# Smaller opening transfers, earlier gathers and later split units in a field-pair interaction kernel

## The chip, the cores and the metric

The kernel runs on all 8 cores of one Trainium2 chip. Each core takes 128 of the 1024 batch rows and does the same program. The metric is the device time in microseconds (us) of the slowest core.

## The reference, cut to what matters

```python
e = jnp.stack([tbl_0[ids[:, 0]], ..., tbl_39[ids[:, 39]]], axis=1)   # (1024, 40, 128)
# row, col: all 780 pairs i < j of the 40 fields
p = e[:, row, :]
q = e[:, col, :]
z = jnp.einsum('bnd,end,bne->bn', p, kernel, q)    # kernel (128, 780, 128)
h = jnp.concatenate([z, dense_ctx], axis=1)        # 780 + 16 columns
h = jnp.maximum(h @ W_top1 + b_top1, 0.0)          # 512
h = jnp.maximum(h @ W_top2 + b_top2, 0.0)          # 256
y = h @ W_top3
```

For each pair the kernel's 128x128 matrix is applied to one field's vector and the result is dotted with the other's. The kernel tensor is 51 MB; every core reads all of it.

## The kernel before

**Units.** The 780 pairs stand in an order of their own (`ordered_pairs`, L69) and are worked in 195 units of four pairs. A unit's matrices are 128 partitions x 512 columns of float32 (256 KB). The pairs of low fields come first, so the units begin while most fields are not yet there: field 12 is first needed as right-hand field (j) in unit 16, field 22 in unit 57, field 24 in unit 69.

**Per unit.** TensorE (PE) multiplies the transposed field j, `xT`, with the unit's raw matrices (L504) into one of six PSUM banks. VectorE (DVE) multiplies with the fields i, and either sums itself (L407) or leaves the sum to ScalarE (ACT, L381).

**Split units.** The units in `SPLIT_RANGES` (L45) take another way: GpSimd (POOL) makes a high and a low part of the unit's matrices (`parts_of_unit`, L342 and L344) and of field j (`parts_of_fields`, L328 and L331), and PE runs three matmuls of a faster kind (L500 to L502) in place of the one. PE waits ahead of a split unit until the low parts of its field group and of its matrices are there (L493, L494).

**Transfers.** SP loads the matrices in order, by `LOAD_SIZES` (L39): eight transfers of 2 units (512 KB), then 22 of 8 units (2 MB), then three of one. At most two are in flight: transfer l is issued when transfer l-2 has landed (L290, L291). The first transfer of 8 units carries units 16 to 23; the one with units 64 to 71 is number 14. The small weights go out behind the transfer of units 24 to 31 (`SMALL_AT`), W2 and W3 behind that of units 152 to 159 (`W2_AT`).

**Gathers.** Each field's 128 table rows (64 KB) are fetched by an indirect DMA that POOL issues (L320). Fields 0 to 11 go out at once. From field 12 on a gather has a place in POOL's order, `GATHER_EVERY` units after the one before, and may have to wait for a transfer: `GATHERS_AFTER[l]` says how many gathers wait until transfer l has landed (L200, L319). Before, fields 12 to 14 wait for transfer 6, 15 to 17 for transfer 7.

**The order on POOL.** All of POOL's work is one list, sorted by a key in units (L348 to L350), and POOL does it strictly in that order. At an equal key a gather (kind 0) stands ahead of the parts of a field group (kind 1), and these ahead of the parts of a unit (kind 2):

```python
work = sorted([(gathered_before(f), 0, f) for f in range(FIELDS)]
              + [(transposed_before(g) + 1, 1, g) for g in range(len(GROUPS)) if x_is_split(g)]
              + [(u - SPLIT_LEAD, 2, n) for n, u in enumerate(SPLIT_UNITS)])
```

`gathered_before(f)` is `GATHER_EVERY * (f - 10)` for f from 12 on. Fields 22 and 23 are one group; it is transposed ahead of unit 53, so its parts have the key 54.

**The transposes and the end.** PE transposes a gathered field (L453) a few units ahead of its first use, through one bank that ACT empties into `xT` (L367). After the last unit the last block of h is transposed (L460), the first layer ends (L475), and the second (L531) and third (L538) follow, each waiting for DVE or ACT.

Of the kernel before, what the change touches and what calls it, by code (L numbers as in the profile page):

```python
# [28 lines left out]
PART = 128  # L29
# [4 lines left out]
COLS = UNIT * EMBED  # L34
UNITS = PAIRS // UNIT
BLOCKS = -(-IN1 // PART)


LOAD_SIZES = [2] * 8 + [8] * ((UNITS - sum([2] * 8) - 3) // 8) + [1] * 3  # L39
RAW = 48  # L40
IN_FLIGHT = 2

RING = 6

SPLIT_RANGES = ((30, 90, 8), (94, 189, 4))  # L45
SPLITS = 4
SPLIT_LEAD = 9

GATHER_EVERY = 3
MISC_BANK, H1_BANK, Y_BANK = 6, 7, 0  # L50
L2_BANKS = (5, 4)
FIELD_SLOTS = 12


GATHERS_FIRST = 12
GATHERS_AFTER = (0, 0, 0, 0, 0, 0, 3, 3, 3, 3, 3, 2)


FIRST_FIELDS = 8
SMALL_AT, W2_AT = 9, 25  # L60
X_LEADS = {0: 1, 1: 3, 2: 4, 4: 6}
Z_LAG = 10
BLOCK_LAG = 4
# [69 lines left out]
def bank(u):  # L133
    return u % RING
# [5 lines left out]

LOADS = [(sum(LOAD_SIZES[:l]), n) for l, n in enumerate(LOAD_SIZES)]

# [69 lines left out]
def tower(nc, dense_ctx, ids, tables, kernels, W1, b1, W2, b2, W3, y):  # L212
    ctx = ExitStack()
    with ctx:
        def sb(name, shape, dt=F32):
            return ctx.enter_context(nc.sbuf_tensor(name, shape, dt))

        def sem(name):
            return ctx.enter_context(nc.semaphore(name))
# [18 lines left out]
        idx = sb("idx", [PART, FIELDS], I32)  # L238
        ident = sb("ident", [PART, PART])
        ones = sb("ones", [1, PART])  # L240
        psum = ctx.enter_context(nc.psum_tensor("psum", [PART, 8 * COLS], F32))

        ids_loaded = sem("ids_loaded")
# [4 lines left out]
        bias_loaded = sem("bias_loaded")  # L248
        w_loaded = sem("w_loaded")
        ident_ready = sem("ident_ready")  # L250
        misc_filled = sem("misc_filled")
        x_ready = sem("x_ready")
        x_high_ready = sem("x_high_ready")
# [17 lines left out]
        def bank_cols(b, start, stop):  # L271
            return psum[:, b * COLS + start:b * COLS + stop]
# [122 lines left out]
        @block.vector  # L395
        def _(dve):
            def multiply(u):
                i = unit_pairs(u)[0][0]
                dots = bank_cols(bank(u), 0, COLS)
                nc.vector.tensor_tensor(dots, dots, x[:, i:i + UNIT, :].rearrange("p n d -> p (n d)"),  # L400
                                        ALU.mult).then_inc(multiplied, 1)

            def multiply_and_sum(u):
                for n, (i, _) in enumerate(unit_pairs(u)):
                    p = u * UNIT + n
                    dots = bank_cols(bank(u), n * EMBED, (n + 1) * EMBED)
                    last = nc.vector.scalar_tensor_tensor(dots, dots, 1.0, x[:, i, :], ALU.mult, ALU.mult,  # L407
                                                          accum_out=h[:, DENSE + p:DENSE + p + 1])
                last.then_inc(dve_summed, 1)


            dve.wait_ge(gathered[0], 16)
            for u in range(UNITS):
                dve.wait_ge(dots_ready, u + 1)
                if ACT_SUMS[u]:
                    multiply(u)
                else:
                    multiply_and_sum(u)

            dve.wait_ge(h1_in_psum, 1)  # L420
            for o in range(OUT1 // PART):
                nc.vector.tensor_scalar_max(l1T[:, o, :], bank_cols(H1_BANK, o * PART, (o + 1) * PART),
                                            0.0).then_inc(l1_ready, 1)
            dve.wait_ge(bias_loaded, 32)
            for o in range(OUT2 // PART):
                dve.wait_ge(l2_in_psum, o + 1)
                nc.vector.tensor_scalar(l2T[:, o, :], bank_cols(L2_BANKS[o], 0, PART),
                                        bias2[:, o:o + 1], 0.0, ALU.add, ALU.max).then_inc(l2_ready, 1)
            dve.wait_ge(y_in_psum, 1)
            nc.vector.tensor_copy(y_row[:, :], psum[0:1, Y_BANK * COLS:Y_BANK * COLS + PART]).then_inc(y_ready, 1)  # L430

        @block.tensor
        def _(pe):
# [36 lines left out]
            def layer1(q):  # L470
                rows = min(PART, IN1 - q * PART)
                pe.wait_ge(block_ready, q + 1)
                pe.wait_ge(w1_loaded[q], 16)
                for o in range(OUT1 // PART):
                    last = nc.tensor.matmul(bank_cols(H1_BANK, o * PART, (o + 1) * PART),  # L475
                                            w1[0:rows, q, o * PART:(o + 1) * PART], hT[0:rows, q % 2, :],
                                            start=False, stop=q == BLOCKS - 1, skip_group_check=True)
                last.then_inc(block_used if q < BLOCKS - 1 else h1_in_psum, 1)

            def unit(u):  # L480
# [24 lines left out]
                                                start=True, stop=True)  # L505
                last.then_inc(dots_ready, 1)

            pe.wait_ge(ident_ready, 3)
            for u in range(UNITS):
                for m, (before, kind, n) in enumerate(MISC):  # L510
# [9 lines left out]
            for q in range(BLOCKS - 1):  # L520
                if block_before(q) + BLOCK_LAG >= UNITS:
                    layer1(q)
            fill_misc(len(MISC) - 1)
            layer1(BLOCKS - 1)


            pe.wait_ge(w_loaded, 32)
            for k in range(OUT1 // PART):
                pe.wait_ge(l1_ready, k + 1)
                for o in range(OUT2 // PART):  # L530
                    last = nc.tensor.matmul(bank_cols(L2_BANKS[o], 0, PART),  # L531
                                            w2[:, k, o * PART:(o + 1) * PART], l1T[:, k, :],
                                            start=k == 0, stop=k == OUT1 // PART - 1)
                    if k == OUT1 // PART - 1:
                        last.then_inc(l2_in_psum, 1)
            for o in range(OUT2 // PART):
                pe.wait_ge(l2_ready, o + 1)
                last = nc.tensor.matmul(psum[0:1, Y_BANK * COLS:Y_BANK * COLS + PART], w3[:, o:o + 1], l2T[:, o, :],  # L538
                                        start=o == 0, stop=o == OUT2 // PART - 1)
# [41 lines left out]
```

## Time and profile before

| what | us |
|---|---|
| median of 3 runs (209.57 to 211.57) | 211.05 |
| the profiled execution, time | 210.21 |
| its span on the slowest core (core 0) | 208.2 |
| spans of the 8 cores | 202.0 to 208.2 |
| PE busy, share of core 0's span | 186.8 (90%) |
| DVE busy | 161.2 (77%) |
| ACT busy | 141.9 (68%) |
| POOL busy | 111.8 (54%) |

The span runs from the first to the last instruction of a core; the profiled execution's time is 2.0 us more than its longest span. A matmul of float32 stands in the trace as two records. A row of the chain of waits has a start, a length and what the time went to; a row of the timeline has a start, a length, engine, line, operation, shapes and count, and in brackets how long the engine was idle before it and what ended that. In both, "x14" is a count of records.

### The profile page before, as it was taken

The numbers are of one execution on the slowest core, as the hardware profiler recorded it, in microseconds if no ns is written. First come the engines' busy times: TensorE is split into PE (matmuls) and PEld (weight loads), VectorE is DVE, ScalarE is ACT, GpSimd is POOL, SyncE is SP. The second block draws the span as 40 slices with busy tenths as digits, with TensorE's granted clock in tenths as the row PEclk, the third lists the DMA queues.
The fourth block names the chain that finished last, engine by engine and source line by source line (L and its number), as shares of the span: only waits on it lengthen the run. The fifth ranks groups of instructions, "written<-read, shape, count | busy, mean of one in ns | idle before, by whom it ended". The sixth has DMA issues, their size and how long they took to land.

```text
span 208.2 us, 3312 instructions; the slowest of 8 cores (202.0 to 208.2 us)
## 1 busy us (share of the span) xinstructions
PE 186.8 (90%) x606; PEld 102.6 (49%) x606; DVE 161.2 (77%) x776; ACT 141.9 (68%) x937; POOL 111.8 (54%) x133
## 2 busy tenths in 40 slices
PE   0159856999999999999999999999999999999976
PEld 0044413545345554555455555565645555555564
DVE  0008941699875999988999989998899998899951
ACT  2012360597884888977896979959888988788800
POOL 4773460073773888784857765297733696600000
PEclk9999995899999999999999999999999999999987
DMA  5899899999999999999999999999999999410000
GB/s 69 226 250 257 201 291 312 312 323 302 343 323 342 323 324 341 326 312 353 321 331 334 346 331 360 316 324 335 318 346 348 334 344 327 177 52 3 0 0 0
DMA packets 8065, 56.13 MB, mean 270 GB/s; under 512 B 1872, under 2 KB 2385, under 8 KB 5230
## 3 DMA queue, kind: packets, MB, share of 16 engines
q1 hardware_dynamic: 6766, 53.31, 78.4%
q0 software_dynamic: 1280, 2.62, 4.8%
q8 instruction: 5, 0.08, 0.2%
q14 instruction: 14, 0.11, 0.1%
HBM read 55.93 MB, written 0.00 MB: 269 GB/s over the span
## 4 chain that ended last, share of the span: by engine, by line
PE 79%; DMA 13%; issue 3%; ACT 3%; DVE 2%; SPq 0%; DVEq 0%
PE psum L504 60%; DMA k_raw<-kernels 8%; DMA x<-tbl,idx 5%; PE psum L502 4%; PE psum L501 4%; PE psum L500 4%; PE psum L475 3%; ACT psum L381 2%; PE psum L531 2%; PE psum L453 2%; DVE psum L407 1%; PE psum L460 1%; PE psum L467 1%; SPq L292 0%; PE psum L538 0%
## 5 line engine op out<-in xcount | busy, mean ns | idle before, releaser
L504 PE MATMUL psum<-k_raw,xT 128*128 128x512 f32 (+3 forms) x368 | 153.7, 557 | 0.0
L381 ACT ACTIVATE psum<-psum 128x128 f32<-128x128 f32 x452 | 118.4, 262 | 35.3 <-DVE psum L400 34.3
L407 DVE SCALAR_TENSOR_TENSOR psum<-psum,x 128x128 f32<-128x128 f32 x328 | 85.1, 325 | 35.0 <-PE psum L504 16.6
L504 PEld LDWEIGHTS psum<-k_raw,xT 128*128 128x128 f32 x368 | 66.9, 197 | 54.3 <-issue 45.5
L381 ACT ACTIVATION_READ_ACCUMULATOR psum<-psum 128x1 f32 x452 | 84.1, 186 | 0.0
L400 DVE TENSOR_TENSOR psum<-psum,x 128x512 f32<-128x512 f32 x113 | 79.7, 716 | 5.1 <-PE psum L504 4.1
L320 POOL DMA_INDIRECT x<-tbl,idx x40 | 38.5, 962 | 16.0 <-issue 7.8
L407 DVE DVE_READ_ACCUMULATOR psum<-psum,x 128x1 f32 x328 | 46.5, 142 | 0.0
L344 POOL TENSOR_TENSOR k_low<-k_raw,k_high 128x512 fp32r<-128x512 f32 x32 | 40.8, 1275 | 2.6
L342 POOL CAST k_high<-k_raw 128x512 fp32r<-128x512 f32 x32 | 19.6, 611 | 27.7 <-DMA k_raw<-kernels 27.4
L453 PE MATMUL psum<-ident,x 128*128 128x128 f32 x39 | 9.5, 304 | 17.5 <-DMA x<-tbl,idx 16.8
L500 PE MATMUL psum<-k_high,xT_high 128*128 128x512 f32 (+2 forms) x36 | 24.9, 691 | 0.1
L367 ACT ACTIVATE xT<-psum 128x128 f32<-128x128 f32 (+2 forms) x25 | 8.1, 325 | 20.1 <-PE psum L453 17.8
L453 PEld LDWEIGHTS psum<-ident,x 128*128 128x128 f32 x39 | 5.6, 149 | 25.5 <-issue 22.5
L328 POOL CAST xT_high<-xT 128x128 fp32r<-128x128 f32 (+2 forms) x11 | 4.6, 416 | 22.3 <-ACT xT L367 21.8
L502 PE MATMUL psum<-k_high,xT_low 128*128 128x512 f32 (+2 forms) x36 | 13.5, 375 | 0.0
L501 PE MATMUL psum<-k_low,xT_high 128*128 128x512 f32 (+2 forms) x36 | 13.4, 373 | 0.0
L500 PEld LDWEIGHTS psum<-k_high,xT_high 128*128 128x128 f32 x36 | 6.8, 190 | 8.1 <-issue 6.4
L501 PEld LDWEIGHTS psum<-k_low,xT_high 128*128 128x128 f32 x36 | 6.8, 190 | 6.7 <-issue 6.7
L331 POOL TENSOR_TENSOR xT_low<-xT,xT_high 128x128 fp32r<-128x128 f32 (+2 forms) x11 | 8.5, 777 | 0.9
L475 PEld LDWEIGHTS psum<-hT,w 128*128 128x128 f32 (+1 forms) x56 | 7.2, 191 | 2.9 <-issue 1.7
L475 PE MATMUL psum<-hT,w 128*128 128x128 f32 (+1 forms) x56 | 7.6, 278 | 0.4 <-ACT hT L373 0.4
(21 smaller groups left out, 25.7 us busy)
## 6 DMA issues: line engine op xcount, KB each, us to landing
k_raw<-kernels SPq DMA_DIRECT2D x22, 2048.0 KB, 13.6
k_raw<-kernels SPq DMA_DIRECT2D x8, 512.0 KB, 6.0
w<-W SPq DMA_DIRECT2D x6, 256.0 KB, 13.8
k_raw<-kernels SPq DMA_DIRECT2D x3, 256.0 KB, 3.2
x<-tbl,idx POOLq DMA_INDIRECT x40, 8.3
w<-W SPq DMA_DIRECT2D x1, 512.0 KB, 13.0
w<-W SPq DMA_DIRECT2D x1, 56.0 KB
idx<-ids SPq DMA_DIRECT2D x1, 20.0 KB, 2.2
```

Source lines behind the costliest of these rows:

```text
L320: nc.gpsimd.indirect_dma_start(x[:, f, :], None, tables[f], bass.IndirectOffsetOnAxis(ap=idx[:, f:f + 1].bitcast(U32), axis=0)).then_inc(g ...
L342: nc.gpsimd.tensor_copy(k_high[:, n % SPLITS, :], raw_cols(u)).then_inc(k_high_ready, 1)
L344: nc.gpsimd.tensor_tensor(k_low[:, n % SPLITS, :], raw_cols(u), k_high[:, n % SPLITS, :].bitcast(F32), ALU.subtract).then_inc(k_low_ready, 1)
L381: last = nc.scalar.activation(products, products, ACT.Copy, accum_out=h[:, DENSE + p:DENSE + p + 1])
L400: nc.vector.tensor_tensor(dots, dots, x[:, i:i + UNIT, :].rearrange("p n d -> p (n d)"), ALU.mult).then_inc(multiplied, 1)
L407: last = nc.vector.scalar_tensor_tensor(dots, dots, 1.0, x[:, i, :], ALU.mult, ALU.mult, accum_out=h[:, DENSE + p:DENSE + p + 1])
L453: last = nc.tensor.transpose(bank_cols(MISC_BANK, k * PART, (k + 1) * PART), x[:, f, :], ident[:, :])
L475: last = nc.tensor.matmul(bank_cols(H1_BANK, o * PART, (o + 1) * PART), w1[0:rows, q, o * PART:(o + 1) * PART], hT[0:rows, q % 2, :], star ...
L500: nc.tensor.matmul(out, xT_high[:, field_slot(j), :], high, start=True, stop=False)
L501: nc.tensor.matmul(out, xT_high[:, field_slot(j), :], low, start=False, stop=False)
L502: last = nc.tensor.matmul(out, xT_low[:, field_slot(j), :], high, start=False, stop=True)
L504: last = nc.tensor.matmul(out, xT[:, field_slot(j), :], raw_cols(u, start, stop), start=True, stop=True)
```

## The change

There are twelve transfers of 2 units at the start where there were eight, so units 16 to 23 come in four transfers and every later transfer's number is three higher (units 64 to 71 are number 17). The gathers stand two units apart in POOL's order instead of three, and wait for other transfers: fields 12 and 13 for transfer 4, 14 and 15 for 5, 16 and 17 for 6, 18 and 19 for 8, 20 and 21 for 10, 22 to 24 for 12 (units 24 to 31), and so on three at a time to 37 to 39 for 17 (units 64 to 71). Split units are 54, 60, 66, 72, 78, 84, 90 instead of 30, 38, 46, 54, 62, 70, 78, 86; from 94 on they are the same. `SMALL_AT` and `W2_AT` move by three and so keep their units. DVE clears an array of zeros at the start, and PE runs three matmuls on it at the end whose results nobody reads.

```diff
-LOAD_SIZES = [2] * 8 + [8] * ((UNITS - sum([2] * 8) - 3) // 8) + [1] * 3
+LOAD_SIZES = [2] * 12 + [8] * ((UNITS - sum([2] * 12) - 3) // 8) + [1] * 3
-SPLIT_RANGES = ((30, 90, 8), (94, 189, 4))
+SPLIT_RANGES = ((54, 91, 6), (94, 189, 4))
-GATHER_EVERY = 3
+GATHER_EVERY = 2
+IDLE_BANK = 3
-GATHERS_AFTER = (0, 0, 0, 0, 0, 0, 3, 3, 3, 3, 3, 2)
+GATHERS_AFTER = (0, 0, 0, 0, 2, 2, 2, 0, 2, 0, 2, 0, 3)
-SMALL_AT, W2_AT = 9, 25
+SMALL_AT, W2_AT = 12, 28
...
+        zeros = sb("zeros", [PART, COLS])
...
+        zeros_ready = sem("zeros_ready")
...
+            nc.vector.memset(zeros[:, :], 0.0).then_inc(zeros_ready, 1)
             dve.wait_ge(gathered[0], 16)
...
+            def keep_busy(b, cols):
+                nc.tensor.matmul(bank_cols(b, 0, cols), zeros[:, 0:PART], zeros[:, 0:cols], start=True, stop=True)
...
+            pe.wait_ge(zeros_ready, 1)
+            keep_busy(MISC_BANK, COLS)
             fill_misc(len(MISC) - 1)
+            keep_busy(IDLE_BANK, PART)
             layer1(BLOCKS - 1)
+            keep_busy(IDLE_BANK, 2 * PART)
```

## Rows read from the trace of the kernel before

**Rows 1.** The page: DMA share in tenths and GB/s in 40 slices, core 0
```profile
DMA  5899899999999999999999999999999999410000
GB/s 69 226 250 257 201 291 312 312 323 302 343 323 342 323 324 341 326 312 353 321 331 334 346 331 360 316 324 335 318 346 348 334 344 327 177 52 3 0 0 0
```

**Rows 2.** Spans and mean granted TensorE clock of two cores
```profile
core 0: 208.2 us, clock 0.975
...
core 5: 206.6 us, clock 0.992
```

**Rows 3.** Timeline of PE, core 0: field 12's transpose, then units 13 to 15
```profile
33.20 0.45 PE L453 MATMUL psum<-ident,x 128*128 128x128 f32 x1 [4.55 <-DMA x<-tbl,idx]
33.44 5.05 PE L504 MATMUL psum<-k_raw,xT 128*128 128x512 f32 x10
```

**Rows 4.** Timeline of PE, core 5: the same place
```profile
32.75 0.45 PE L453 MATMUL psum<-ident,x 128*128 128x128 f32 x1 [2.52 <-DMA x<-tbl,idx]
32.99 4.30 PE L504 MATMUL psum<-k_raw,xT 128*128 128x512 f32 x10
```

**Rows 5.** Timeline of PE, core 4: units 13 to 15
```profile
29.95 2.82 PE L504 MATMUL psum<-k_raw,xT 128*128 128x512 f32 x10
```

**Rows 6.** Chain of waits in order of time, core 5, up to unit 38
```profile
7.58 4.98 DMA k_raw<-kernels
12.57 4.85 DMA k_raw<-kernels
17.44 6.28 DMA k_raw<-kernels
23.74 11.36 DMA k_raw<-kernels
35.12 16.35 DMA k_raw<-kernels
51.52 0.62 POOL k_high L342
...
58.64 0.24 issue
58.88 0.47 PE psum L500
```

**Rows 7.** Timeline of POOL, core 5: a gather behind a transfer; a group's parts
```profile
23.98 0.94 POOL L320 DMA_INDIRECT x<-tbl,idx  x1 [6.31 <-DMA k_raw<-kernels]
...
76.77 0.98 POOL L320 DMA_INDIRECT x<-tbl,idx  x1
77.76 0.40 POOL L328 CAST xT_high<-xT 128x256 fp32r<-128x256 f32 x1
78.24 0.72 POOL L331 TENSOR_TENSOR xT_low<-xT,xT_high 128x256 fp32r<-128x256 f32 x1
```

**Rows 8.** Timeline of SP, core 5: ten transfers issued; transfer 16 issued
```profile
1.19 24.15 SPq L292 DMA_DIRECT2D k_raw<-kernels  x10
...
80.33 0.33 SPq L292 DMA_DIRECT2D k_raw<-kernels  x1
```

**Rows 9.** Timeline of SP, core 7: transfers 9 and 10 issued
```profile
24.19 0.33 SPq L292 DMA_DIRECT2D k_raw<-kernels  x1
...
31.29 0.33 SPq L292 DMA_DIRECT2D k_raw<-kernels  x1
```

**Rows 10.** Chain of waits, core 5: units 55 to 61, and split unit 62's first matmul
```profile
76.27 6.01 PE psum L504 x14
82.28 0.23 PE psum L500
```

**Rows 11.** Chain of waits, core 5: the end
```profile
199.03 0.49 issue
...
201.77 1.81 PE psum L531 x14
```

**Rows 12.** Chain of waits, core 0: the second layer
```profile
201.90 3.34 PE psum L531 x14
```

## The prediction

> **What bounds the kernel now.** I read the page's slices first: from the sixth slice of 5.2 us to the thirty-fourth the DMA engines show 9 tenths in every slice, and the rate is mostly between 300 and 360 GB/s; before the seventh it is 201 to 291 [rows 1]. So from 26 to 177 us there is hardly any idle DMA time with which a transfer could come earlier; it can only change places with another. The table says PE is busy 90% of core 0's span. Both are near their limit: PE takes 6.01 us for seven units, 0.86 each [rows 10], and needs a transfer of 8 units about every 7 us; they arrive about as fast. What decides is how far the data are ahead of PE, and that is a few microseconds in the opening.
>
> Second, the spans: core 0 is last with 208.2, core 5 follows with 206.6 [rows 2]. Third, PE's timeline shows why core 0 is last: ahead of unit 13 PE stood 4.55 us for field 12's gather, and units 13 to 15 then took 5.05 us [rows 3] where core 4 took 2.82 [rows 5]. Core 5 waited 2.52 there and took 4.30 [rows 4]. Core 0 also spent 3.34 us on the second layer [rows 12], core 5 1.81 [rows 11].
>
> Fourth, core 5's chain: transfer after transfer up to 51.47 (35.12 + 16.35), when units 32 to 39 have landed, then POOL's work in POOL's order, and only at 58.88 the first matmul of split unit 38 [rows 6]. That is 7.4 us from landing to matmul: the parts of unit 38's matrices, which wait for that transfer, stand in POOL's list ahead of field 18's parts, which PE needs too. So whatever stands on POOL ahead of a field's parts and waits for a transfer passes that wait on to PE. After this PE runs without a gap to the end of the units.
>
> **The change part by part.** I work on core 5, since core 0 loses its special losses (below).
>
> *What it takes away.* Field 12's gather waits for transfer 4 instead of 6, so the wait at unit 13 and its slow units go. Units 30, 38 and 46 are no longer split, so POOL's 7.4 us behind the landing go. On core 5 PE can start unit 32 when its transfer lands, which I put at 52.0 (51.5 plus half a microsecond for the earlier gathers and small transfers, by the terms below). Six units of 0.86, two field transposes and a block's are 5.7, so unit 38 starts at 57.7 instead of 58.9. From there to unit 60 it took 80.6 - 58.9 = 21.7 (unit 60 is five units into the row that starts at 76.27 [rows 10]), with 38 and 46 not split about 21.8. PE would be at unit 60 at 79.5, 1.1 us earlier.
>
> *What it puts in the way.* Unit 60 is now split, and needs the parts of fields 22 and 23. They have the key 54 in POOL's list. The gather of field 37 has 2 x 27 = 54 as well, stands first by its kind, and waits until transfer 17 has landed: units 64 to 71. Queued behind it on POOL are exactly these parts, and PE waits for them. In the kernel before, field 37's key was 81, far behind. So unit 60 may not start before:
>
> 1. Units 64 to 71 land. Before that was transfer 14; SP issues transfer 16 when it lands, at 80.33 on core 5 [rows 8], so 80.3.
> 2. Shift by smaller transfers. Between 7.58 and 23.72 three steps of the chain took 4.98, 4.85 and 6.28 us, each covering two transfers of 512 KB [rows 6], so 2.4 to 3.1 each, with gathers beside them all the time. Four with fewer gathers: I take 2.6 each, 10.4. They replace one transfer of 2 MB: transfer 9 was issued at 1.19 + 24.15 - 0.33 = 25.0 [rows 8], so transfer 7 had landed then, and transfer 8 landed at 23.74 + 11.36 = 35.1 [rows 6]: 10.1. The shift is +0.3; from below 4 x 2.4 gives -0.4; from above, core 7 had its 2 MB in 31.29 - 24.19 = 7.1 [rows 9], which gives +3.3.
> 3. Shift by earlier gathers. Field 28's gather was issued at 76.77 [rows 7], so some 27 had landed when units 64 to 71 did; after the change 36 are issued and some 35 landed. About four of the eight more fall beside the small transfers, inside the 2.6. The other four are 0.26 MB, at about 325 GB/s [rows 1] 0.8 us. Bounds: 0 and 1.6 (all eight).
> 4. POOL's steps: 0.26 from a landing to the gather behind it (23.72 to 23.98 [rows 6, 7]), 0.99 to the first part, 0.48 to the second, 0.72 for it [rows 7], 0.24 to the matmul [rows 6]: 2.7.
>
> That is 80.3 + 0.3 + 0.8 + 2.7 = 84.1, against 80.6 before: **+3.5**. PE stands from 79.5 on, 4.6 us. Everything gained in the opening is spent in this wait; a late gather, a late transfer of units 24 to 31 or a late first split unit 54 would be too, up to 4.6 us.
>
> *The clock behind the wait.* Units 13 to 15 took 2.2 us more on core 0 after 4.55 us of waiting, 1.5 more on core 5 after 2.52 [rows 3 to 5]; core 0's mean granted clock was 0.975 of 2.4 GHz, core 5's 0.992 [rows 2]. Bounds 0 and 2.2; I take **+1.8**.
>
> *From unit 60 on.* Six split units instead of four up to 90: a split unit is three matmuls of 0.23, 0.69, an ordinary one 0.86 [rows 10], so -0.3. The first split matmul after a wait took 0.47 [rows 6], +0.2. Later split units don't wait: POOL's waits there are for transfers that lead PE by 4.6 us more than now.
>
> *The dummy matmuls.* The first has the shape of a unit, 0.86, and stands in a gap of 0.49 [rows 11]: +0.4. The two smaller ones fit their gaps. If they keep the clock up, the second layer takes 1.81 everywhere; that gives core 0 up to 1.5 [rows 11, 12], core 5 nothing.
>
> *At nothing.* DVE's clearing of the zeros: DVE has no unit to work on until PE has done the first. Three more issues on SP, 0.33 each [rows 8]: SP waits for landings most of the time. `SMALL_AT` and `W2_AT` keep their place in the data.
>
> Sum on core 5: 206.6 + 3.5 + 1.8 - 0.3 + 0.2 + 0.4 = 212.2. Core 0 goes the same way less up to 1.5 us of its second layer, and what it lost at unit 13 goes too; I put it about 1 us below. The profiled execution took 210.21 for a span of 208.2, so 2.0 more: 214.2. The median of the three runs shown is 0.84 above that execution; I add half of it: **214.6**.
>
> **The rivals.** *The small transfers cost more.* If core 5's four transfers stand to the 2 MB one as core 7's would (+3.3) and all eight gathers are paid (1.6), with the longer loss of clock (2.2), core 5 ends at 206.6 + 2.4 + 3.3 + 1.6 + 2.2 + 0.3 = 216.4, time 218.8. For it: two of the three steps of [rows 6] are near 2.5 per transfer, but one is 3.1. Against: core 5's own 2 MB took 10.1. The Trainium skill, "DMA: Bandwidth & Descriptors", section "Anatomy of one DMA — SWDGE (gpsimd) path", has a rule that speaks for this rival: a DMA costs 2.0 us plus its bytes at 436 GB/s. By it four transfers of 512 KB one after the other are an estimated 12.8 us and one of 2 MB 6.8, +6.0 where I have +0.3, and the time would be 220.3. The page's fit is for DMAs that GpSimd issues; with two in flight the trace has 2.4 to 3.1 each, so it doesn't agree.
>
> *The wait is short and the clock stays.* If units 64 to 71 land when they did (80.3) and PE loses no clock, core 5 ends at 206.6 + 2.4 + 0.3 = 209.3, time 211.7. For it: the large transfer at this place was slow on core 5, so nothing is lost by cutting it. Against: eight gathers more must pass the same DMA engines, and every wait over 2.5 us in the rows was followed by slow units.
>
> *Faster: the transfers stay ahead of POOL.* If units 64 to 71 land by 76.8 on core 5, field 37's gather holds nobody up, PE is at unit 60 at 79.5, and core 5 ends at 206.6 - 1.1 - 0.3 + 0.4 = 205.6, core 0 below it: time 207.6, with the 0.4 as above 208.0. It decides from a landing at 79.5 - 2.7 = 76.8, which is 3.5 us earlier than before. Against it: the DMA engines have nothing idle to give after 26 us, and more bytes stand ahead of these units. For it: the cut transfers may fill the stretch from 20 to 31 us, where the rate was 201 to 291 [rows 1].
>
> **How the numbers follow.** The long wait 0.56, its own range 213.0 to 216.6; small transfers costing more 0.10; the short wait 0.22; faster 0.12. About 1% is what a measurement of this kernel can tell from no change, so the edges are 208.9 and 213.2. Of the long wait 0.48 is slower and 0.08 within; the short wait is 0.19 within and 0.03 slower; the dear transfers are slower; of the last, 0.10 is faster and 0.02 within. Together faster 0.10, within 0.29, slower 0.61. The range that leaves out the faster rival and the upper end of the dear transfers is 211.0 to 217.4.
>
> **What would show it.** Right: PE's waits show one of 3 to 6 us ahead of unit 60's first matmul (L500 of the kernel before), ended by POOL's low part of fields 22 and 23; on POOL a gather that sat idle until a transfer landed, just ahead of that part; the granted clock falls there. The wait at unit 13 is gone. The landing of units 64 to 71 is at 80 to 83 on the slowest core. Wrong: POOL reaches field 37's gather after transfer 17 has landed, and PE runs through unit 60. If the wait is there but the time isn't longer, then term 1, the lead of the data, was mis-sized.

## The result: 3.5% slower, and the profile after

The changed kernel takes 217.2 and 219.1 us in the two executions that can be compared, the kernel before 209.6 to 211.6: a ratio to before of 1.035, 95% interval 1.028 to 1.043, or 218.5 us by the 211.1 of before, where 214.6 was forecast. In many executions of either kernel some cores show a mean granted clock near 0.86 (0.96 to 1.00 on the others) and take some 20 us longer; spans and times below are of cores at the higher clock, in the profiled execution cores 2 to 7, and a kernel has a ratio only where all eight stood there in several executions.

Spans and mean granted clock of the six cores, which answer to [rows 2]:

```profile
core 2: 210.4 us, clock 0.984
core 3: 214.1 us, clock 0.976
core 4: 212.7 us, clock 0.976
core 5: 216.5 us, clock 0.968
core 6: 210.9 us, clock 1.000
core 7: 215.0 us, clock 0.976
```

All are longer, core 5 by 9.9 us. Its chain of waits (start, us, what) through unit 60, which answers to [rows 10]:

```profile
68.08 0.81 PE psum L509 x2
68.89 17.13 DMA k_raw<-kernels
86.01 0.26 issue
86.27 0.94 POOL x L324
87.22 0.01 issue
87.22 0.41 POOL xT_high L332
87.64 0.07 issue
87.71 0.73 POOL xT_low L335
88.44 0.09 issue
88.53 0.76 PE psum L505
```

PE's row and POOL's rows for the same place (timelines of core 5; in brackets the idle time before an instruction and what ended it), which answer to [rows 7]:

```profile
88.53 0.76 PE L505 MATMUL psum<-k_high,xT_high 128*128 128x512 f32 x1 [5.78 <-POOL xT_low L335]
```

```profile
82.54 0.98 POOL L324 DMA_INDIRECT x<-tbl,idx  x1
86.27 0.94 POOL L324 DMA_INDIRECT x<-tbl,idx  x1 [2.76 <-DMA k_raw<-kernels]
87.22 0.40 POOL L332 CAST xT_high<-xT 128x256 fp32r<-128x256 f32 x1
87.71 0.72 POOL L335 TENSOR_TENSOR xT_low<-xT,xT_high 128x256 fp32r<-128x256 f32 x1
```

These rows show a gather on POOL that waited until units 64 to 71 had landed at 86.0, right behind it the parts of fields 22 and 23, and PE, which stood for 5.78 us and was released by them. Before, PE passed here at 80.6 without a gap. The granted clock falls there (stretch and its length, busy time of PE, PEld, DVE, ACT and POOL with counts, granted clock, DMA share, GB/s):

```profile
85.50:92.40 6.90, 3.87 (x6) 2.16 (x7) 1.21 (x2) 1.21 (x8) 5.66 (x7) 0.51 1.02 324
```

It is at the 1.2 GHz level for these 6.9 us, after PE had been idle since 82.75. The second difference is at the opening. The wait at unit 13 of [rows 3, 4] is gone, but on cores 4 to 7 units 4 to 13 are late by another one (chain of core 7):

```profile
18.26 0.86 PE psum L509 x2
19.12 4.65 issue
23.77 0.48 PE psum L458
24.25 3.05 PE psum L509 x8
27.30 2.32 issue
29.61 0.34 PE psum L458
```

"Issue" is time in which the engine waited for nothing that the profile shows. Unit 13 starts at 37.1 to 38.5 us on the four cores of that die and at 28 to 29 on the other four; before it was 30 to 33 on all. I call this the late start. From there to the end of unit 59 PE of these four cores has a single gap of 0.54 us and takes 44.9 us on each, so the late start alone puts it at unit 60 at 82.0 to 83.4. On cores 2 and 3 PE comes there at 81.1 and 82.7 for another reason: it waits 4.3 and 6.5 us for the transfer of units 24 to 31. The end, which answers to [rows 11, 12] (chain of core 5):

```profile
208.74 0.86 PE psum L515 x2
209.60 0.12 PE psum L465
...
211.22 0.63 PE psum L515 x2
211.85 1.66 PE psum L546 x14
```

The first dummy stands in the path, and the second layer takes 1.66 us on all six cores, where it took 1.81 to 3.34.

### The profile page after: what moved, and what is told of

The parts are those of the page before. It is cut to its first block, busy times and chain, and to the rows that moved or that the text cites. A ratio compares the mean times of both kernels' runs of the same rounds, so it can differ in the third digit from the quotient of the medians.

```text
span 235.7 us, 3312 instructions; the slowest of 8 cores (210.4 to 235.7 us)
## 1 busy us (share of the span) xinstructions
PE 210.9 (89%) x609; PEld 112.9 (48%) x609; DVE 166.4 (71%) x777; ACT 142.4 (60%) x937; POOL 106.3 (45%) x123
## 4 chain that ended last, share of the span: by engine, by line
PE 75%; DMA 19%; DVE 3%; ACT 2%; issue 1%; SPq 0%; DVEq 0%
PE psum L509 57%; DMA k_raw<-kernels 19%; PE psum L505 4%; PE psum L507 3%; PE psum L506 3%; PE psum L480 3%; ACT psum L385 2%; DVE psum L411 2%; PE psum L458 1%; PE psum L546 1%; PE psum L515 1%; DVE psum L404 1%; PE psum L465 0%; PE psum L472 0%; PE psum L553 0%
## 5 line engine op out<-in xcount | busy, mean ns | idle before, releaser
L509 PE MATMUL psum<-k_raw,xT 128*128 128x512 f32 (+3 forms) x374 | 174.5, 611 | 7.0 <-DMA k_raw<-kernels 7.0
L411 DVE SCALAR_TENSOR_TENSOR psum<-psum,x 128x128 f32<-128x128 f32 x328 | 85.4, 324 | 38.1 <-PE psum L509 35.9
L509 PEld LDWEIGHTS psum<-k_raw,xT 128*128 128x128 f32 x374 | 74.1, 215 | 70.1 <-issue 56.6
L404 DVE TENSOR_TENSOR psum<-psum,x 128x512 f32<-128x512 f32 x113 | 79.9, 707 | 23.7 <-PE psum L509 19.6
L324 POOL DMA_INDIRECT x<-tbl,idx x40 | 38.0, 951 | 40.4 <-DMA k_raw<-kernels 30.8
L411 DVE DVE_READ_ACCUMULATOR psum<-psum,x 128x1 f32 x328 | 46.5, 142 | 0.0
L348 POOL TENSOR_TENSOR k_low<-k_raw,k_high 128x512 fp32r<-128x512 f32 x31 | 39.3, 1269 | 2.5
L346 POOL CAST k_high<-k_raw 128x512 fp32r<-128x512 f32 x31 | 18.9, 610 | 26.2 <-PE psum L507 21.5
L505 PE MATMUL psum<-k_high,xT_high 128*128 128x512 f32 (+2 forms) x33 | 27.6, 837 | 2.1 <-DVE psum L411 2.1
L332 POOL CAST xT_high<-xT 128x256 fp32r<-128x256 f32 (+1 forms) x7 | 3.4, 489 | 27.2 <-ACT xT L371 27.2
L480 PEld LDWEIGHTS psum<-hT,w 128*128 128x128 f32 (+1 forms) x56 | 8.3, 218 | 2.7 <-issue 2.0
L480 PE MATMUL psum<-hT,w 128*128 128x128 f32 (+1 forms) x56 | 8.7, 306 | 0.1
L507 PEld LDWEIGHTS psum<-k_high,xT_low 128*128 128x128 f32 x33 | 7.2, 218 | 1.3
```

The costliest lines, as they stand in the source:

```text
L324: nc.gpsimd.indirect_dma_start(x[:, f, :], None, tables[f], bass.IndirectOffsetOnAxis(ap=idx[:, f:f + 1].bitcast(U32), axis=0)).then_inc(g ...
L346: nc.gpsimd.tensor_copy(k_high[:, n % SPLITS, :], raw_cols(u)).then_inc(k_high_ready, 1)
L348: nc.gpsimd.tensor_tensor(k_low[:, n % SPLITS, :], raw_cols(u), k_high[:, n % SPLITS, :].bitcast(F32), ALU.subtract).then_inc(k_low_ready, 1)
L505: nc.tensor.matmul(out, xT_high[:, field_slot(j), :], high, start=True, stop=False)
L507: last = nc.tensor.matmul(out, xT_low[:, field_slot(j), :], high, start=False, stop=True)
L509: last = nc.tensor.matmul(out, xT[:, field_slot(j), :], raw_cols(u, start, stop), start=True, stop=True)
```

## The experiments

"Landing" of a transfer below is the time at which SP issues the transfer that waits for it, as a mean over the eight cores; a table collects them at the end.

**Field 37 out of the way**, four times the same edit of the changed kernel:

```
-    return GATHER_EVERY * (f - GATHERS_FIRST + 2) if f >= GATHERS_FIRST else -UNITS
+    return GATHER_EVERY * (f - GATHERS_FIRST + 2) + (f == 37) if f >= GATHERS_FIRST else -UNITS
```

> The changed kernel, with one gather moved by one place: field 37's key is 55, so that it stands behind the parts of fields 22 and 23 on GpSimd. Theory 'order on GpSimd' (unit 60 waits because that gather waits for units 64 to 71): the wait of some 3 to 6 us ahead of unit 60 and the slow clock behind it go; unit 66, whose own matrices have landed with units 64 to 71 and whose parts now stand behind two gathers, may wait up to 3 us; time about 213. Rival 'late data' (TensorE would stand a few units later anyway, since units 64 to 71 land late): the wait only moves to unit 64 and the time stays at 217 or more.

> The changed kernel with field 37's gather put one place later in POOL's list, behind the parts of fields 22 and 23: the same edit as in the first experiment, for its time on a chip of its own. Theory: the wait ahead of unit 60 is the whole of what can be given back, PE passes unit 60 without a gap, and the time is 3 to 5 us below the changed kernel's, 0.5 to 2 us above before (ratio 1.002 to 1.012), since the opening is still late by the transfers that land 4 us later. Rival: the late landings cost the same by themselves: PE then waits for units 64 to 71 or 72 to 79 in place of unit 60, and the time stays at 1.03 or above.

> The changed kernel with field 37's gather one place later in POOL's list, a third time, for a ratio to the kernel before. Theory: the wait ahead of unit 60 and the slow units behind it are worth 4 to 5 us of the 7.4, and what stays is the opening: late transfers on cores 0 to 3, late units 4 to 13 on cores 4 to 7. The slowest core's span is 210.5 to 213 and the ratio 1.008 to 1.020. Rival: the wait only moves (to units 64 to 71 or 72 to 79), and the ratio stays at 1.03 or above.

> The changed kernel with field 37's gather one place later in POOL's list, for its ratio to before, which is still wanting. Theory, from the spans of undisturbed cores so far (206.6 to 213.2, the slowest of an execution 212 to 213): 214 to 215.3 us, ratio 1.013 to 1.022, so the hold by field 37 is worth 3 to 4 us of the 7.4 and the late opening the rest. Rival: 1.03 or above, the wait only moves.

POOL of core 6 in the first of them:

```profile
82.23 0.98 POOL L324 DMA_INDIRECT x<-tbl,idx  x1 [0.15 <-issue]
83.22 0.40 POOL L332 CAST xT_high<-xT 128x256 fp32r<-128x256 f32 x1
83.70 0.73 POOL L335 TENSOR_TENSOR xT_low<-xT,xT_high 128x256 fp32r<-128x256 f32 x1
84.90 0.98 POOL L324 DMA_INDIRECT x<-tbl,idx  x1 [0.47 <-DMA k_raw<-kernels]
```

The parts come before the gather that waits, and PE goes from unit 59 to 60 without a gap on cores 5, 6 and 7. So the hold is field 37's, as forecast. A smaller one lies under it: where PE comes early, field 36's gather and unit 60's own parts, which wait for units 56 to 63, keep it for 0.4 to 1.4 us (0.72 and 1.14 on cores 0 and 2 of the third run). No wait is left at unit 66. The cores of the four runs span 206.0 to 213.2, the slowest of most executions 212 to 213, which with the 2.0 us beside the span is 214 to 215. None of the 24 executions gives a ratio, so the edit's worth, 3 to 4 us, is read from cores alone. What is left on the slowest cores is the late start: their unit 13 starts at 41 to 42, and from there to the end of the span they all take 170.7 to 170.9 us (42.1 and 213.0 on core 5 of the first run, 41.8 and 212.6 on core 3 of the third).

**The gathers.** A gather every three units again, in the changed kernel (`GATHER_EVERY = 3`):

> The changed kernel with the gathers three units apart in GpSimd's order, as before the change; transfers, split units and dummy matmuls stay changed. 'Order on GpSimd': no wait ahead of unit 60 nor 66; time 211 to 213, what is left being the later landings. 'Late data': 217 or more. If the gathers' crowding of the DMA engines were what made the landings late, units 64 to 71 would land 1.5 us or more earlier than in the changed kernel (83.2 on average over the cores); otherwise within 1 us of it.

Units 64 to 71 land at 79.3 instead of 83.3, with 28 gathers issued by then instead of 37, and no wait is left at unit 60 or 66. The late start stays (die of cores 4 to 7: unit 13 at 36 to 42, spans 208.4 to 213.1 in the profiled execution). It has no ratio. The other way round, the later gathers alone, with field 37 one place later so that it holds nobody up:

```
-SPLIT_RANGES = ((30, 90, 8), (94, 189, 4))
+SPLIT_RANGES = ((54, 91, 6), (94, 189, 4))
...
-GATHER_EVERY = 3
+GATHER_EVERY = 2
...
-GATHERS_AFTER = (0, 0, 0, 0, 0, 0, 3, 3, 3, 3, 3, 2)
+GATHERS_AFTER = (0, 0, 0, 0, 0, 0, 3, 3, 4, 3)
...
-    return GATHER_EVERY * (f - GATHERS_FIRST + 2) if f >= GATHERS_FIRST else -UNITS
+    return GATHER_EVERY * (f - GATHERS_FIRST + 2) + (f == 37) if f >= GATHERS_FIRST else -UNITS
```

> The later gathers alone: the kernel before with a gather every two units from field 18 on (four fields at transfer 8, three at each later one), fields 12 to 17 where they were, eight transfers of 2 units, field 37 one place later in POOL's list so that it holds nobody up, and the splits of the changed kernel. Theory: the eight or so gathers more that stand ahead of units 64 to 71 cost more than their bytes, since the times of the changed kernel with a gather every three and every two units differ by 4 us there: units 64 to 71 land 2 to 4 us later than before on the average core (80 to 82 us instead of 77.7), 0.25 to 0.5 us for each gather. Rival, as the prediction had it: they cost their bytes at the rate of the stretch, 0.8 to 1.6 us, and the landing is at 78.5 to 79.3. For the early stall: unit 13 starts at 29 to 34 us on all cores, since fields 12 to 17 come no sooner.

They land at 81.3, inside what the theory said. From units 16 to 23 to units 64 to 71 it is 46.5 us, 2.3 more than the 44.2 of the kernel before. Over all runs this stretch is 44.6 to 46.9, mean 45.8, with 35 to 37 gathers out at its end (ten runs) and 42.5 to 45.5, mean 44.0, with 28 to 30 (ten runs). The ranges overlap; by the means some seven gathers cost 1.8 us, 0.25 each, where I had 0.2 and charged four. The queue's row says much the same (packets, MB, share of 16 engines; core 5 of the changed kernel):

```profile
q0 software_dynamic: 1280, 2.62, 5.3%
```

5.3% of 216.5 us over 40 gathers is 0.29 us each. The one time that can be compared is 212.5; unit 13 starts at 30 to 34 on all cores.

**The sizes alone**, gathers for the same units as before:

```
-LOAD_SIZES = [2] * 8 + [8] * ((UNITS - sum([2] * 8) - 3) // 8) + [1] * 3
+LOAD_SIZES = [2] * 12 + [8] * ((UNITS - sum([2] * 12) - 3) // 8) + [1] * 3
...
-GATHERS_AFTER = (0, 0, 0, 0, 0, 0, 3, 3, 3, 3, 3, 2)
+GATHERS_AFTER = (0, 0, 0, 0, 0, 0, 3, 3, 0, 0, 0, 3, 3, 3, 2)
...
-SMALL_AT, W2_AT = 9, 25
+SMALL_AT, W2_AT = 12, 28
```

> The kernel before with twelve transfers of 2 units at the start, gathers waiting for the same units as before (fields 18 to 20 for units 22 and 23, 21 to 23 for units 24 to 31, and so on). Theory 'small transfers are dear': units 24 to 31 land 3 us or more later than before (40.6 on average), everything behind them too, and the time is 213 to 215. What the forecast said (0.3 us for the sizes): landings within 1 us, time 211.

Units 24 to 31 land at 42.7, 2.0 later than before, and units 64 to 71 at 80.1, 2.4 later: between the theory's 3 and the forecast's 1. The four small transfers take 11.5 us from the landing of units 14 and 15, one of 2 MB takes 9.0 to 10.4 in the kernels that have it with two in flight. No core has the late start (unit 13 at 27.7 to 30.3), and the cores span 204.5 to 211.1 over its executions (202.0 to 208.2 in the profiled one of the kernel before). It has no ratio.

The changed kernel with eight small transfers (fields 18 to 21 wait for units 16 to 23, then three fields for each transfer of 8 units):

```
-LOAD_SIZES = [2] * 12 + [8] * ((UNITS - sum([2] * 12) - 3) // 8) + [1] * 3
+LOAD_SIZES = [2] * 8 + [8] * ((UNITS - sum([2] * 8) - 3) // 8) + [1] * 3
...
-GATHERS_AFTER = (0, 0, 0, 0, 2, 2, 2, 0, 2, 0, 2, 0, 3)
+GATHERS_AFTER = (0, 0, 0, 0, 2, 2, 2, 0, 4, 3)
...
-SMALL_AT, W2_AT = 12, 28
+SMALL_AT, W2_AT = 9, 25
```

> The changed kernel with eight transfers of 2 units again; gathers of fields 12 to 17 as changed, 18 to 21 for units 16 to 23, then three for each transfer of 8 units, so that field 37 waits for units 64 to 71 as in the change. 'Order on GpSimd': unit 60 still waits, but for a landing at about 78 to 79 (average over the cores) in place of 83; time 213 to 215. 'Late data' by small transfers alone: no wait, time 210 to 211. 'Late data' by the gathers: the landing stays near 83 and the time at 217 or more.

The mean granted clock is 0.86 to 0.87 on every core of this profile, and PE came to unit 60 only at 82 to 87, so neither its time nor its wait tells anything. The landing does: 80.1, 3.2 earlier than in the changed kernel, if later than the 78 to 79 expected.

**Three small transfers in flight**, with the sizes alone, with the changed kernel, with the kernel before (up to the eighth there), and with field 37 behind:

```
-                if l >= IN_FLIGHT:
-                    sp.wait_ge(k_loaded[l - IN_FLIGHT], 16)
+                flight = 3 if l < 12 else IN_FLIGHT
+                if l >= flight:
+                    sp.wait_ge(k_loaded[l - flight], 16)
```

> The transfer sizes alone (twelve of 2 units, gathers for the same units as before), but with three small transfers in flight instead of two up to the twelfth. Theory: the small transfers are dear because two of them in flight don't keep the DMA engines full between issue and landing; with three, units 64 to 71 land 1 to 2.5 us earlier than with two (80.1 us on the average core), at 77.5 to 79, and the rate between 25 and 35 us is above the 240 GB/s of the changed kernel, near 300. Rival: what makes them dear is the cost of each transfer on the DMA engines themselves or the gathers between them, and the landing stays at 79.5 to 80.5.

> The changed kernel with three instead of two small transfers in flight up to the twelfth, nothing else. Theory: units 16 to 23 land 1.5 to 3 us earlier than in the changed kernel (33.5 to 35 on the average core instead of 36.4), units 64 to 71 some 2 us earlier (81 to 82 instead of 83.3), and as unit 60 waits for these the time is 1 to 2.5 us below the changed kernel's (ratio to before 1.023 to 1.031); the wait at unit 60 stays, 2 to 4 us. Rival: the gathers take up what is won, units 64 to 71 land at 83 or later, and the ratio is 1.035.

> The kernel before with three instead of two transfers in flight up to the eighth, nothing else. Theory: what helped with twelve small transfers was the third in flight, not their number: units 16 to 23 land at 31.5 to 33 us on the average core (33.5 before), units 64 to 71 1 to 2 us earlier than before, and the ratio is 0.990 to 0.997. Rival: the second large transfer and the gathers take the DMA engines' time as they did, the landings are those of before within 0.5 us, and the ratio is 0.997 to 1.003.

> The changed kernel with field 37's gather one place later and three small transfers in flight up to the twelfth. Theory: with both causes out, what stays of the loss is the late start of units 4 to 13, on the four cores of one die: cores without it span 202 to 206, those with it 209 to 213; ratio 1.008 to 1.018. Rival: the late start goes too, as transfers and gathers come otherwise, all cores span 202 to 207 and the ratio is 0.985 to 0.998.

With a third in flight the four transfers that replaced the large one take 9.8 us instead of 11.5, and units 64 to 71 land at 78.2 with the sizes alone (80.1 with two). The ratio to before is 0.9946, interval 0.991 to 0.998: half a per cent faster. The theory holds for the landing; the rate did not come near 300 (on core 5 it is 275 and 204 GB/s from 25 to 30 and 30 to 35 us, 242 and 216 with two in flight), so why the third helps stays open. But a third in flight helps the kernel before as well: there units 64 to 71 land at 74.8, further forward than I expected and 3.4 ahead of the twelve with three. So not all of what it gives the twelve is what two in flight had cost them. The one time of that kernel that can be compared is 211.3, no gain; unit 13 starts at 34.8 and 36.5 on cores 0 and 3. In the changed kernel they land at 76.0, far earlier than expected, and PE still waits 2.4 and 2.7 us ahead of unit 60 on cores 6 and 7; cores 0 to 3 have the late start, unit 13 at 40.6 to 43.4, and span 211.6 to 214.3. The fourth is the telling one. It takes 216.3 to 217.2 in six executions, in each of which one die is 7 to 10 us longer than the other:

```profile
core 1: 214.3 us, clock 0.968
core 2: 212.9 us, clock 0.976
...
core 6: 207.9 us, clock 1.000
core 7: 205.7 us, clock 0.991
die 0 (median of its cores): 213.3 us, clock 0.980
die 1 (median of its cores): 206.3 us, clock 0.996
```

With field 37 and the dear transfers gone, the die without the late start is as fast as before and the other is 7 us longer. PE of core 1, whose unit 13 starts at 43.5, from there on:

```profile
43.49 2.76 PE L510 MATMUL psum<-k_raw,xT 128*128 128x512 f32 x10
46.15 0.33 PE L459 MATMUL psum<-ident,x 128*128 128x128 f32 x1
```

On all four late cores the span is unit 13's start and 170.8 us more, as in the runs above, and the other four, which start it at 29.5 to 31.1, take 174 to 177 from there. So the late cores lose nothing more behind unit 13. Before took 210.5 (median) beside it, so the late start by itself, a longer one here (unit 13 at 41.3 to 43.5), costs 6 us, nearly as much as the whole change.

**Dummies alone, splits alone.** First the kernel before with the change's zeros and its three `keep_busy` calls:

> The kernel before with the zeros and the three dummy matmuls alone. Theory: the first dummy costs 0.4 us at the end of the units, the others fit into gaps, so the time is within 0.5 us of before (ratio 0.997 to 1.003), and the second layer takes 1.8 us on every core instead of 3.3 on the one where it was long. Rival: the dummies stand in no gap and the time goes up by their whole length, 0.9 to 1.2 us. A side question: units 4 to 13 started 6 to 10 us late on cores 4 to 7 in the changed kernel (unit 13 at 37 to 38 us) and not where only the transfer sizes were changed; if the zeros or the dummies do that, unit 13 is at 35 us or later here on some cores; if they don't, it is where it was before, 29.7 to 33.3.

The dummies: from the last product of the first layer ahead of them to the end of the third layer it is 5.9 us on core 5 for 5.7 before, second layer 1.66 on every core; spans 201.6 to 208.1, none late at unit 13 (30 to 32). That is within the 0.5 us expected at the end of the kernel; there is no ratio.

> The kernel before with the split units moved alone (30, 38 and 46 no longer split, 54 to 90 every sixth). Theory: POOL's work between the landing of units 32 to 39 and unit 38 is gone, so unit 38 starts 1.0 to 2.5 us earlier than before and the time is 0.7 to 2 us shorter (ratio 0.990 to 0.997), as landings stay where they were (units 64 to 71 at 77 to 78 us on the average core). Rival: PE is held a little later by the landing of units 40 to 47 or 48 to 55 anyway, and the time is the same. For the side question: if the moved splits cause the late start of units 4 to 13 on cores 4 to 7, unit 13 is at 35 us or later here.

(Edit: `SPLIT_RANGES = ((54, 91, 6), (94, 189, 4))` in the kernel before.) With the splits moved, PE takes 7.2 us from unit 32 to unit 39 on the mean of the cores instead of 7.9, and starts unit 61 0.3 us earlier than before, but unit 73 0.4 later; two executions took 209.4 and 210.9, the same as before. The gain was given back at unit 72, which is split now and where PE stands for 0.4 to 1.2 us on five cores (POOL, core 6):

```profile
87.32 0.61 POOL L342 CAST k_high<-k_raw 128x512 fp32r<-128x512 f32 x1 [2.45 <-DMA k_raw<-kernels]
88.02 1.26 POOL L344 TENSOR_TENSOR k_low<-k_raw,k_high 128x512 fp32r<-128x512 f32 x1
89.44 0.98 POOL L320 DMA_INDIRECT x<-tbl,idx  x1 [0.16 <-issue]
90.42 0.40 POOL L328 CAST xT_high<-xT 128x256 fp32r<-128x256 f32 x1
90.90 0.72 POOL L331 TENSOR_TENSOR xT_low<-xT,xT_high 128x256 fp32r<-128x256 f32 x1
```

Unit 72's own parts wait for its transfer ahead of the parts of fields 24 and 25: the same pattern as at unit 60. Neither theory had it. With units 54 to 86 split as before and only 30, 38 and 46 whole (`SPLIT_RANGES = ((54, 90, 8), (94, 189, 4))`):

> The kernel before with units 30, 38 and 46 no longer split and nothing else (54 to 86 every eighth stay, so unit 72 isn't split as it was where the splits alone were moved). Theory: what POOL no longer puts behind the landing of units 32 to 39 is kept to the end: unit 38 starts 1.2 to 2.5 us earlier than before, no new wait stands at units 66 to 78, the landings are as before (units 64 to 71 at 77 to 78.5 us), and after 0.5 us for the three units that are whole again the time is 0.5 to 1.5 us below before (ratio 0.993 to 0.998). Rival: the gain goes into a wait for the landing of units 40 to 47 or 48 to 55, or for POOL at unit 70 or 78, and the ratio is 0.998 to 1.005.

The ratio is 0.9978, interval 0.995 to 1.0006: at most a little faster, on the edge between theory and rival; the landings of this run were 2.2 us later than before, against both, and nothing in the edit explains that. It ran on the same chip as the later gathers alone and the three in flight, whose landings may therefore be late by as much.

**The late start.** Early gathers of fields 12 to 17 with eight small transfers and a gather every three units:

```
-SPLIT_RANGES = ((30, 90, 8), (94, 189, 4))
+SPLIT_RANGES = ((54, 91, 6), (94, 189, 4))
...
-GATHERS_AFTER = (0, 0, 0, 0, 0, 0, 3, 3, 3, 3, 3, 2)
+GATHERS_AFTER = (0, 0, 0, 0, 2, 2, 2, 0, 3, 3, 3, 2)
```

> The kernel before with the split units moved, and the gathers of fields 12 to 17 two transfers sooner, but with eight transfers of 2 units and a gather every three units as before, without dummies. Theory: unit 13 starts at 28 to 30 us on all cores, the landings stay within 1 us of before (units 24 to 31 at 41 to 42, 64 to 71 at 78 to 79 on the average core), and the time is 1 to 3 us shorter than before (ratio 0.985 to 0.995), mostly from the core that was last. Rival: earlier gathers move every landing back by 2 us or more, as they seemed to in the changed kernel, and the time is no shorter than before. For the side question: if earlier gathers cause the late start of units 4 to 13 on cores 4 to 7, unit 13 is at 35 us or later here, and not where the splits alone are moved.

Unit 13 starts at 36 to 38 on cores 4 to 7, while the splits alone had it at 29 to 34, and the landings are not moved (77.0): the early gathers bring the late start, not through the transfers. There is no ratio; the one time that can be compared is 212.4, where I had expected less than before. PE's and ACT's timelines on core 7:

```profile
18.08 0.27 PE L453 MATMUL psum<-ident,x 128*128 128x128 f32 x1
25.55 0.47 PE L453 MATMUL psum<-ident,x 128*128 128x128 f32 x1 [6.33 <-issue]
```

```profile
17.22 0.28 ACT L367 ACTIVATE xT<-psum 128x128 f32<-128x128 f32 x1 [1.78 <-PE psum L453]
25.22 0.28 ACT L367 ACTIVATE xT<-psum 128x128 f32<-128x128 f32 x1 [7.72 <-issue]
28.93 0.28 ACT L367 ACTIVATE xT<-psum 128x128 f32<-128x128 f32 x1 [3.43 <-remote]
```

ACT only has to drain what PE transposed, and starts 6.9 and 2.9 us after that; PE's next transpose comes right behind ACT's drain. Up to 24.6 us POOL issues one gather after the other. The reverse, in the changed kernel with field 37 behind:

```
-GATHERS_AFTER = (0, 0, 0, 0, 2, 2, 2, 0, 2, 0, 2, 0, 3)
+GATHERS_AFTER = (0, 0, 0, 0, 0, 0, 3, 3, 2, 0, 2, 0, 3)
```

> The changed kernel with field 37's gather one place later and with fields 12 to 17 gathered at the transfers 6 and 7 as before, not at 4 to 6; all else as changed. Theory: the late start of units 4 to 13 on cores 4 to 7 comes from the run of eighteen gathers without a pause, so it is gone (unit 13 at 28 to 33 us on all cores), and with no wait at unit 60 the time is that of the transfers alone: ratio 1.000 to 1.010. Rival: the late start has another cause (the dummies, the order of the later gathers), unit 13 is at 35 us or later on cores 4 to 7, and the ratio is that of the kernel with the gathers of fields 12 to 17 early, 1.010 to 1.020.

Unit 13 is at 28 to 30 on all cores, so the late start at units 4 to 13 is gone. But on cores 0 to 3 a stop of the same kind comes later, from 31.4 to 36.7 on core 0, where POOL issues ten more gathers without a pause from 22.5 to 34.7, and unit 16 starts at 36.9 to 38.6 instead of 31.1 to 32.4 (core 0, PE, DVE and ACT):

```profile
36.71 0.48 PE L458 MATMUL psum<-ident,x 128*128 128x128 f32 x1 [5.35 <-remote]
36.72 0.30 DVE L411 SCALAR_TENSOR_TENSOR psum<-psum,x 128x128 f32<-128x128 f32 x1 [5.36 <-remote]
```

```profile
33.12 0.20 ACT L385 ACTIVATION_READ_ACCUMULATOR psum<-psum 128x1 f32 x1 [1.14 <-issue]
```

"Remote" stands where no engine of the core is seen to have released the instruction. Three engines stop together, and within ACT's own pairs of instructions, between which there is no wait, a microsecond passes. The run has no ratio.

**A version from the parts that helped**, sizes with three in flight and units 30, 38 and 46 whole:

> A version that might beat both: the kernel before with twelve small transfers, three of them in flight, gathers for the same units as before, and units 30, 38 and 46 not split. Theory: the third in flight gives 0.5% as it did alone, and PE passes unit 38 1 to 2 us sooner since nothing of POOL stands behind the landing of units 32 to 39: ratio 0.987 to 0.994. Rival: as with the split units moved alone, the gain at unit 38 is given back, and the ratio is that of the third in flight alone, 0.994 to 0.998.

The ratio is 1.002, interval 0.997 to 1.008: a miss. Three of cores 0 to 3 have unit 13 at 36 us, and these are the last.

| kernel | small transfers, in flight | units 14, 15 land | 16 to 23 | 64 to 71 | gathers out by then |
|---|---|---|---|---|---|
| before | 8, two | 24.5 | 33.5 | 77.7 | 30 |
| changed | 12, two | 25.2 | 36.4 | 83.3 | 37 |
| every three units | 12, two | 25.1 | 36.0 | 79.3 | 28 |
| sizes alone | 12, two | 24.4 | 35.9 | 80.1 | 30 |
| changed, eight small | 8, two | 25.2 | 35.3 | 80.1 | 37 |
| every two units alone | 8, two | 25.2 | 34.9 | 81.3 | 37 |
| sizes, three in flight | 12, three | 22.9 | 32.7 | 78.2 | 30 |
| changed, three in flight | 12, three | 21.6 | 31.4 | 76.0 | 35 |
| before, three in flight | 8, three | 21.6 | 31.2 | 74.8 | 29 |

Landings that no edit explains differ by 1 to 2 us between chips and executions (the four runs with field 37 behind, 81.6 to 82.3, and the changed kernel, 83.3; the kernel before, 77.7, and the one with only units 30, 38 and 46 whole, 79.9).

## Why the prediction was wrong

*The opening gain (-1.1): wrong.* Unit 32 was to start at 52.0 on core 5; it started at 54.9, and PE stood at unit 60's door at 82.75 instead of 79.5. Two causes did this at once: units 32 to 39 landed at 54.9 (terms 2 and 3), and the late start let PE come there no sooner, with no wait from unit 13 on.

*The order on POOL: right.* Field 37's gather held the parts of fields 22 and 23, and these held PE, on every core; taken out of the way, the wait went.

*Terms 2 and 3, the shift of the landing: the step that failed.* Term 1, the 80.3 of before, stands; units 64 to 71 landed at 86.0 on core 5, 5.7 later, where I had +0.3 and +0.8 and had named 80 to 83 as the sign. On the mean of the cores it is 5.6 (83.3 - 77.7). Four small transfers took 2.8 us each ((36.4 - 25.2) / 4), not 2.6, and the 2 MB one took 9.0 on the mean, between core 7's 7.1 and core 5's 10.1, of which I took the one that makes the change cheap: +2.2 us for +0.3, inside the bound of 3.3 that I had kept. The gathers cost 1.8 by the means of all runs and 2.3 in the run that had them alone, for 0.8, beyond their bound of 1.6. That leaves 1.1 to 1.6 of the 5.6 that no run accounts for, as much as landings differ from run to run. For the sizes a cause was tested in part: with a third in flight the four take 9.8 us. The Trainium skill, "DMA: Bandwidth & Descriptors", section "Anatomy of one DMA — SWDGE (gpsimd) path", charges a fixed 2.0 us to each DMA that GpSimd issues, which leans the same way. The estimate by it, 12.8 us for the four, is near the 11.2 measured, but its 6.8 for the one of 2 MB is not near 9.0, so its 220.3 stands close to the result by a sum that the traces do not bear out.

*Term 4 and the clock: right.* From 86.01 to 88.53 is 2.5 us (2.7 forecast). The 6.9 us at the 1.2 GHz level cost an estimated 1.9: PE was busy for 3.87 of them, and at the full clock half of that would do (1.8 forecast).

*The end: +0.2 for +0.4*, with a second layer of 1.66 on all cores. On core 5 the sum is then 7.9 at unit 60 (88.5 - 80.6), 1.8 of clock, -0.3, 0.2 and 0.2: 9.8 of the 9.9 measured.

*What no term had: the late start.* It did not add to the time, as the wait at unit 60 lies behind it and covers it. That is why taking out field 37 gives back only half: the late start then sets the end, as the 170.8 us behind unit 13 show. On core 5, 37.9 and 170.8 would be 208.7 without the hold, 2.1 above before; the hold and its clock are the other 7.8 of the 9.9. The prediction said so of late gathers and transfers ("would be too, up to 4.6 us"), but not of this. Of its rivals the dear transfers came nearest (218.8 against 218.5), for the reasons that it names: small transfers and gathers both dearer. That it is so near is luck in part: its shift of 4.9 is made of 3.3 for the sizes, too much, and 1.6 for the gathers, too little. A chance of 0.10 was too little for it, since core 7's row already spoke against my value.

## What to carry to other kernels

On an engine that works through one list in order, look at what each entry waits for, not only at what it does: any entry that waits for a transfer passes that wait to all behind it, and moving entries by a key can put a late transfer ahead of an early need. When one loss covers another, an experiment that takes one out shows only the difference; take both out before you price either. Where transfers are cut, try more of them in flight: here the four that replaced a large one took 11.5 us with two and 9.8 with three, and that kernel was half a per cent faster than before.

## What was not expected of the hardware

The late start: PE, DVE and ACT of the four cores of one die (which one differed between chips) stood for 2 to 6 us at a time in the opening, while the DMA engines of core 5 of the changed kernel moved 205 to 247 GB/s. PE waited for ACT's drain there, but what ACT waited for had been done 6.9 us before in the rows above, and nothing in the trace holds it. Every run of the seven kernels that issue eighteen gathers in a row, from 3 to some 25 us with hardly a pause, had it, ten runs in all. Two kinds of kernel with fields 12 to 17 after a pause had something like it: later (units 13 to 16, with field 37 behind), or on some cores of a die (with three transfers in flight). The other kernels start unit 13 at 28 to 34 us on every core, the kernel before among them. What stops the engines was not settled: no run changed the number of gathers without their times. The loading of instructions does not show as its cause: on core 7 of the changed kernel the DMA queues moved only transfers and gathers from 5 to 32 us, and two of its stops lie there. And the second layer runs in 1.66 us behind the dummies, 1.81 to 3.34 without.
